# Weight loads in another order, and GpSimd's products of the second half all folded to four planes

### What is the reference?

```python
def _L0_attn_ref(x, norm_w, x_proj_w, dt_proj_w, dt_proj_b, A_log, D, out_proj_w):
    xn = _rmsnorm(x, norm_w)
    proj = jnp.einsum('bld,pd->blp', xn, x_proj_w)
    delta_lo, Bs, Cs = jnp.split(proj, [DT_RANK, DT_RANK + STATE], axis=-1)
    delta = jax.nn.softplus(jnp.einsum('blr,dr->bld', delta_lo, dt_proj_w) + dt_proj_b)
    A = -jnp.exp(A_log)
    ...
    def step(h, inp):
        dt, bt, ct, xt = inp
        dA = jnp.exp(dt[..., None] * A)
        h = dA * h + dt[..., None] * bt[:, None, :] * xt[..., None]
        y = jnp.einsum('mdn,mn->md', h, ct)
        return (h, y)
    ...
    return jnp.einsum('bld,od->blo', y + x * D, out_proj_w)

def _L0_ffn_ref(x, w_gate, W1, b1, W2, b2):
    ...
    gate = jax.nn.softmax(flat_x @ w_gate.T, axis=-1)
    topk_scores, topk_idx = jax.lax.top_k(gate, TOP_K)
    cw = (jax.nn.one_hot(topk_idx, N_EXPERTS, dtype=flat_x.dtype) * topk_scores[..., None]).sum(axis=1)
    h = jax.nn.gelu(jnp.einsum('td,edh->teh', flat_x, W1) + b1, approximate=False)
    y = jnp.einsum('teh,ehd->ted', h, W2) + b2
    out = jnp.einsum('ted,te->td', y, cw)
    return out.reshape(B, S, D)

x = x + _layernorm(_L0_attn_ref(_layernorm(x), ...))
x = x + _layernorm(_L0_ffn_ref(_layernorm(x), ...))
```

### What does the change do?

HALVED decides which of GpSimd's products it folds from eight planes to four: before, in the second half, those of the odd groups; after, all of them (24 folds instead of 16). On SP, four w_up loads are issued at the very start, the batch in the first half takes the other four and w_down 6 and 7, w_down 4 and 5 follow once b_slots has been read, and w_down 0 to 3 come last.

```diff
-HALVED = [POOL_MADE[i] and (i >= HSTEPS // 2 if h == 0 else g % 2 > 0) for i, (h, g, _) in enumerate(ORDER)]
+HALVED = [POOL_MADE[i] and i >= HSTEPS // 2 for i in range(STEPS)]
...
             sp.dma_start(late[:, :], late_in).then_inc(late_loaded, 16)
+            for e in range(4):
+                sp.dma_start(w_up[:, e, :], W1[e]).then_inc(ffn_loaded, 16)
...
             for n in range(2):
-                load_up(2 * n)
-                load_up(2 * n + 1)
+                load_up(4 + 2 * n)
+                load_up(5 + 2 * n)
                 widen_c(7 + n)
-            load_up(4)
+            load_down(6)
+            load_down(7)
             widen_c(9)
             store_c(1)
...
-            load_up(5)
-            load_up(6)
-            load_up(7)
+            sp.wait_ge(b_turned, 2 * HALVES)
+            load_down(4)
+            load_down(5)
             store_c_full(1)
             widen_c(14)
 
             sp.wait_ge(u_turned, CHUNKS)
 
-            for e in range(EXPERTS):
+            for e in range(4):
                 load_down(e)
                 if e % 2 == 1:
                     widen_c(15 + e // 2)
+            widen_c(17)
+            widen_c(18)
```

### What did one profiled run look like?

One profiled execution on the slowest core, in us unless ns is written; L12 is line 12 of the kernel. 1 busy time (PEld: TensorE's weight loads), 2 busy tenths in 40 slices (PEclk: granted clock), 3 DMA queues, 4 the chain that ended last, 5 costly groups with the idle time before them and its releaser, 6 DMA issues.

```text
span 182.3 us, 3772 instructions; the slowest of 8 cores (178.0 to 182.3 us)
## 1 busy us (share of the span) xinstructions
PE 158.6 (87%) x1279; PEld 134.1 (74%) x1281; DVE 134.7 (74%) x267; ACT 110.7 (61%) x286; POOL 100.3 (55%) x109
## 2 busy tenths in 40 slices
PE   5569589999989972997699999899999999999990
PEld 1335459889878752864579978789988999999990
DVE  5568668999989984494989899999999834332123
ACT  7179992999999996901334333253525468768550
POOL 8720226677667714453886869979599803212001
PEclk9996858999999999579999999999999999999999
DMA  5107563389353979999023122132000000000000
GB/s 84 40 14 169 113 120 80 101 222 265 114 108 91 259 158 218 231 216 221 28 70 106 58 59 61 58 83 93 0 14 5 0 0 16 4 0 0 18 0 14
DMA packets 20522, 16.01 MB, mean 88 GB/s; under 512 B 9224, under 2 KB 15000, under 8 KB 20504
## 3 DMA queue, kind: packets, MB, share of 16 engines
q1 hardware_dynamic: 20504, 15.78, 36.8%
HBM read 13.35 MB, written 1.51 MB: 82 GB/s over the span
## 4 chain that ended last, share of the span: by engine, by line
PE 34%; DMA 17%; ACT 13%; issue 12%; DVE 12%; POOL 6%; SPq 4%; POOLq 0%; DVEq 0%; ACTq 0%
ACT decay L837 8%; PE y_bank L1173 8%; PE h_bank L1157 8%; DVE state L1383 7%; DMA w_down<-in_W 6%; DMA c_sb<-c_parts_dram 3%; DMA c_wide<-c_full_dram 3%; PE c_rows L1093 3%; POOL term L702 3%; PE drive L1052 3%; DMA c_parts_dram<-cb_part 3%; DVE term L1398 2%; PE c_rows L1069 2%; PE drive L1173 2%; DMA low<-in_low 2%
## 5 line engine op out<-in xcount | busy, mean ns | idle before, releaser
L1383 DVE TENSOR_TENSOR_SCAN state<-decay,drive 128x512 f32<-128x512 f32 x64 | 76.4, 1211 | 8.4 <-ACT decay L837 3.2
L702 POOL TENSOR_TENSOR term<-state,c_wide 128x512 f32<-128x512 f32 x32 | 40.8, 1275 | 35.3 <-DVE state L1383 24.8
L876 ACT ACTIVATE hidden<-h_bank,late 128x128 f32<-128x128 f32 x96 | 30.0, 364 | 43.5 <-PE h_bank L1157 43.4
L837 ACT ACTIVATE decay<-delta,a_neg 128x252 f32<-128x252 f32 (+1 forms) x88 | 45.3, 607 | 1.9 <-DVE state L1383 1.9
L1157 PE MATMUL h_bank<-z2T,w_up 128*128 128x128 f32 x192 | 31.2, 285 | 1.6 <-DMA w_down<-in_W 1.3
L1052 PE MATMUL drive<-b_spread,u_rows 128*128 128x128 bf16 x256 | 26.2, 227 | 4.6 <-DVE state L1383 3.1
L1052 PEld LDWEIGHTS drive<-b_spread,u_rows 128*128 128x128 bf16 x256 | 18.2, 102 | 11.9 <-issue 6.4
L1157 PEld LDWEIGHTS h_bank<-z2T,w_up 128*128 128x128 f32 x192 | 25.3, 191 | 2.2 <-DMA w_down<-in_W 1.5
L1173 PE MATMUL y_bank<-w_down,hidden 128*128 128x128 f32 x192 | 25.7, 277 | 0.6 <-DVE ffn_acc L1458 0.6
L1173 PEld LDWEIGHTS y_bank<-w_down,hidden 128*128 128x128 f32 x192 | 23.3, 192 | 1.2 <-issue 1.0
L1093 PE MATMUL y_bank<-term,early 128*128 128x128 f32 x112 | 17.8, 304 | 3.4 <-POOL term L708 3.2
(11 more groups left out here) (184 smaller groups left out, 203.0 us busy)
## 6 DMA issues: line engine op xcount, KB each, us to landing
c_wide<-c_full_dram SPq DMA_DIRECT2D x32, 256.0 KB, 4.5
w_up<-in_W SPq DMA_DIRECT2D x8, 256.0 KB
w_down<-in_W SPq DMA_DIRECT2D x8, 256.0 KB
c_full_dram<-hidden SPq DMA_DIRECT2D x4, 256.0 KB, 4.5
b_spread<-b_rep SPq DMA_DIRECT2D x24, 32.0 KB, 2.7
x_in<-in_x SPq DMA_DIRECT2D x2, 128.0 KB, 3.0
out<-z_tok SPq DMA_DIRECT2D x4, 64.0 KB, 1.5
c_parts_dram<-cb_part SPq DMA_DIRECT2D x2, 96.0 KB, 6.4
```

Source lines behind the costliest of these rows:

```text
L702: made = nc.gpsimd.tensor_tensor(term_of(i), state[:, i % STATE_RING, :].rearrange("p (n t) -> p n t", t=CHUNK), c_wide[:, p % C_RING, :, ...
L837: nc.scalar.activation(decay[:, slots, :, n, 1:CHUNK], steps.rearrange("p (h w t) -> p h w t", w=HCHUNKS, t=CHUNK)[:, :, :, 1:CHUNK], ACT. ...
L876: nc.scalar.activation(hidden[:, unit % HIDDEN_RING, :], up_bank(unit)[:, 0:P], ACT.Gelu, bias=b_up[:, e, k:k + 1]).then_inc(hidden_ready, 1)
L1383: nc.vector.tensor_tensor_scan(state[:, i % STATE_RING, :], decay[:, decay_slot(h, g), w, :, :].rearrange("p n t -> p (n t)"), drive[i % 2 ...
```

### What were the times without the change?

| | before |
|---|---|
| median of 3 runs | 184.47 us (184.42 to 186.16) |
| profiled execution, own time | 184.09 us |
| its span, slowest core (core 6) | 182.3 us |
| busy: PE / DVE / ACT / GpSimd | 158.6 / 134.7 / 110.7 / 100.3 us |
| DVE scans (L1383) | 64 of 1211 ns |
| GpSimd products (L702) | 32 of 1275 ns |
| GpSimd folds (L708) | 16 of 726 ns |
| GpSimd idle for c_wide transfers | 9.8 us in 3 waits |
| DMA share, 60 to 80 us | 1.01 |
| granted TensorE clock, 60 to 80 us | 0.83 |

### Faster or slower?

Slower: a run takes 0.94% more time than it did.

The changed kernel took 186.11 us in the median against 184.67 us before it: a ratio of 1.0094, with a 95% interval of 1.0067 to 1.0122, so about 1.7 us slower. The profiled execution took 185.0 us with a span of 183.1 us (184.09 and 182.3 us before); it is the shortest of the 23 executions of the changed kernel, so the trace may show less than the usual loss.

The account below looks back on a forecast made before the run. It took transfers to bound the kernel from about 58 to 85 us, and full DVE and TensorE from about 104 to 140 us. Terms: 1.3 + 0.7 + 1.2 - 0.7 = 2.5 us less, 182.0 us, range 179.8 to 184.3.

Parts of the forecast that it names:

- a wait for w_down that goes: At the first expert matmul, 85.44 us: the last w_down lands near 75 us, so the whole 1.3 us wait goes.
- a wait for a slice of C: GpSimd's 5.09 us wait for c_wide, behind three w_up loads on SP: two loads remain ahead, 0.7 us less.
- shorter sums on TensorE: Eight more products folded: TensorE sums four planes, not eight, 3.6 us less in all, of which 1.2 us credited.
- a fold in front of a norm on GpSimd: At mid_scale, 106.26 us, which starts as GpSimd's add ends, DVE behind it: one fold on the path, 0.7 us more.
- the larger batch at 36 to 41 us: On SP, six loads instead of five: delays SP's wait for the stored C by about 1 us.
- The way to the other side: Larger batch stalls GpSimd 1.5 us more at 50 to 60 us; DVE loses 0.7 us at three norms and gates; 185.5 us.

### Why was the prediction wrong?

It forecast 182.0 us, 2.5 us less, by a sum of four terms: 1.3 us for a wait for w_down that goes, 0.7 us off a wait for a slice of C, 1.2 us for shorter sums on TensorE, and 0.7 us against it for a fold in front of a norm on GpSimd. The kernel came out at 186.11 us against 184.67 in the medians, 0.94% slower by the ratio (interval 0.67 to 1.22%), which is 1.7 us. Of the 4.2 us between forecast and outcome the new order of loads makes about 2.6 us (2.0 less forecast, about 0.6 more measured) and the folds about 1.6 us (0.5 less forecast, about 1.1 more measured); each is measured to about 0.7 us.

**The main cause of the slowdown is two of the eight new folds on GpSimd, those of steps 44 and 48, which make DVE late for the second tile's norm and gate.** With those two taken out of the changed kernel the ratio to the kernel before was 0.997 (0.9929 to 1.001) instead of 1.0094: about 2.3 us. The stretch between GpSimd's products of steps 44 and 50 shows it, with the cores less than 1 us apart: 13.7 us in the mean of the cores before, 15.6 us with all folds, 14.5 us without that of step 44, 13.7 us without either. The folds alone, with the old order of loads, made the kernel slower by 0.62% (0.22 to 1.01%).

**Where the step failed: the price of a late GpSimd.** The prediction saw that mid_scale, the small result by which GpSimd scales a norm, stood behind GpSimd's add and that DVE stood behind mid_scale, and priced it with the length of one fold, 0.7 us. The price was too low, and there were two such places, not one.
- The wait was 0.94 to 1.46 us on DVE, more than a fold. The likely reason is that the earlier products had their folds as well: on the slowest core GpSimd was idle for at most 0.17 us before its products of steps 38 to 44, where it had been idle up to 1.10 us. The delay didn't end on DVE: TensorE waited 1.13 us for DVE's next add, and on three of eight cores the granted clock fell to one half (1.2 GHz) for 3.4 us as that wait ended, so that eight matmuls took 1.90 us on the slowest core, and 1.13 us on a core where the clock stayed.
- The second place was missed altogether. The fold of step 48 pushed a GpSimd add of 1.26 us over a DVE instruction of 8 columns in the choice of the experts (its output is called "first"), which then took 1.11 us instead of 0.32; TensorE's wait behind it grew from 0.55 to 1.80 us. This isn't a semaphore wait, so no sum of waits shows it beforehand. The trace of before did hold a sign: the same instruction took 0.23 us for the first tile and 0.92 us for the third, on every core, where GpSimd's add ran beside it. With only the fold of step 44 taken out the ratio was 1.0033 (0.999 to 1.0076), halfway, and the stretch 14.5 us, so the two places cost about the same, 1.1 us and 0.8 us of the stretch.

That it is lateness at these hand-overs and not GpSimd's total work follows from the six folds that stayed: with them and the new loads the kernel took 0.997 of the time before (0.9929 to 1.001), and with the new loads alone 1.0032 (0.9996 to 1.0067). So the six cost nothing. Whether they gave the 1.2 us of the third term, for the shorter sums on TensorE, stays open: the two ratios are 0.6% or 1.1 us apart but their intervals overlap, and in the profiled executions the time from step 32 to the end is 0.7 us shorter with the six folds, 0.5 us of it before step 36.

**The loads: the wait went and the gain didn't come.** The first expert matmul's wait for w_down is gone in all eight cores, as forecast. But the new order of loads alone gave a ratio of 1.0032 (0.9996 to 1.0067), where the first two terms promised 2.0 us less. The failed step is that the larger batch at 36 to 41 us, six loads instead of five, was charged with about 1 us against one wait only. The batch delays a small store of the second half's C; SP waits until it has landed, then issues the loads of that C and everything behind them. GpSimd's waits for slices of C between 64 and 75 us did fall, from 3.12 to 1.09 us in the mean of the cores, more than the 0.7 us forecast; those between 40 and 64 us rose from 1.06 to 2.66 us. With two of the six loads moved behind the others, the order of loads gave a ratio of 0.9732 (0.9645 to 0.9819; 1.9% less in the medians, from six executions): the waits before 64 us were 0.38 us, the granted clock from 60 to 90 us was 0.97 instead of 0.90, and the first expert matmul began at 78.5 instead of 81.7 us. So the batch ate the gain, and more of it than the prediction had hoped for. This run doesn't separate how much of its gain over the kernel before is the batch (four loads against five) and how much is the lighter traffic after 58 us; a batch of four under the old order wasn't tried.

**The way to the other side was named and held too unlikely.** The prediction described a larger batch that stalls GpSimd by 1.5 us more at 50 to 60 us and a longer GpSimd chain that costs DVE at norms and gates, with 185.5 us, and gave slower by over 1% a chance of 0.07. Both parts happened: 1.4 us more of waits for C before 64 us in the changed kernel (1.6 us with the new loads alone), and the hand-overs at one norm and one gate, which cost 1.9 us together where it had put 0.7 us at each of three. The measured time, 186.11 us, lies above the range of 179.8 to 184.3 us.

### What carries over to other kernels?

Before work is added to a helper engine, mark each point where a busy engine waits for one of its small results, or runs a small instruction beside one of its long ones, and look at what stands in front of that point; slack over the whole span doesn't show it. Here two of eight added folds cost about 1.2% and the other six cost nothing, and leaving those two out needed one condition. When loads are moved earlier, ask which small transfer with a waiter shares their queue: two loads of 256 KB in front of a store of 96 KB cost this kernel two to three per cent that the same loads didn't cost 25 us later.

### What did the runs show of the hardware?

A DVE instruction can be held for the whole length of a GpSimd instruction that began just before it. The second tile's zn_tok, the output of the norm that waits for mid_scale (128x128 f32, a tensor_scalar in SBUF), took 0.34 or 0.35 us in every core of the kernels before and after, and 1.09 to 1.28 us in every core of the kernel in which a GpSimd add of 1.27 us started just before it; it ended 0.08 or 0.09 us after the add. The second tile's "first" (128x8 f32, the same kind) took 0.31 or 0.32 us in every core before and 0.72 to 1.14 us in every core after. The instruction behind it, "chosen" (128x8 f32, two inputs in SBUF), took 0.76 us beside GpSimd's fold of y_acc and 0.23 us in the kernel where that fold came later. DVE's product, which reads one input from PSUM, took 0.65 to 0.69 us every time, whatever GpSimd did beside it.

The page "SBUF — State Buffer" of the Trainium skill, section "Who interferes with whom", says that DVE's second pair of ports is GpSimd's only one, that tensor_scalar can take it in its 2-port mode and an instruction with two SBUF inputs takes its read side, and that whoever starts first keeps it for the whole instruction while the other fully blocks. The traces agree: the held instructions end 0.02 to 0.09 us after GpSimd's instruction, whatever their own length. One detail is not settled by them: "chosen" is recorded as starting 0.01 to 0.02 us ahead of the fold that holds it.

A transfer's place in one queue changed the time with the volume the same. All three orders of loads move 16.01 MB; the time differed by two to three per cent between a batch of six and one of four.
